# A GpSimd queue for the weight pieces, and later steps for the softmax reciprocals

**Trace summary.** How to read it: one execution, slowest core, us unless ns; L and a number is a source line. 1 busy time by engine, 2 the same in 40 slices (tenths; PEclk the granted TensorE clock), 3 DMA queues, 4 the chain that set the end, 5 groups by cost and what they waited for, 6 DMA issues and landing times.

```text
span 3593.2 us, 49092 instructions; the slowest of 8 cores (3552.0 to 3593.2 us)
## 1 busy us (share of the span) xinstructions
PE 3276.9 (91%) x18148; PEld 1362.2 (38%) x18148; DVE 1504.5 (42%) x2067; ACT 919.3 (26%) x1021; POOL 212.5 (6%) x318
## 2 busy tenths in 40 slices
PE   5898888887888778599999999999999999999999
PEld 2332222232322222144444444444444444444444
DVE  3445554664566456222233333346666651111111
ACT  5244444443444345400022222210000000000000
POOL 0000000000000000000011111111111110000000
PEclk9889999998999889799999999999999999999999
DMA  8236663666366645542244444544454444333321
GB/s 229 65 88 152 145 151 84 157 156 141 91 156 163 139 105 161 100 130 97 84 167 182 173 176 166 182 149 172 171 183 172 172 168 137 116 119 100 106 74 50
DMA packets 202985, 496.56 MB, mean 138 GB/s; under 512 B 75136, under 2 KB 116480, under 8 KB 173952
## 3 DMA queue, kind: packets, MB, share of 16 engines
q1 hardware_dynamic: 173600, 400.90, 35.4%
q0 software_dynamic: 23968, 82.86, 10.8%
q10 hardware_dynamic: 5184, 9.67, 0.8%
HBM read 453.74 MB, written 57.41 MB: 142 GB/s over the span
## 4 chain that ended last, share of the span: by engine, by line
PE 73%; DMA 13%; DVE 6%; issue 4%; SPq 4%; ACT 1%; DVEq 0%; POOL 0%; ACTq 0%; POOLq 0%
PE PP L681 34%; PE PP L700 17%; PE PP L650 6%; PE R L531 6%; DMA RB<-rec_d 4%; PE R L538 4%; SPq L284 3%; DMA rec_d<-rec 3%; PE CX L599 2%; PE psA L572 2%; DMA GST<-w 2%; DMA sum_d<-SUMS 1%; DMA bv_s<-bv 1%; DMA rsm<-sum_d 1%; DVE RAW L753 1%
## 5 line engine op out<-in xcount | busy, mean ns | idle before, releaser
L681 PE MATMUL PP<-XNT,T 128*128 128x512 bf16 x5632 | 1215.9, 379 | 1.8 <-DVE SOUT L904 1.8
L681 PEld LDWEIGHTS PP<-XNT,T 128*128 128x128 fp8e4 x5632 | 550.9, 98 | 666.3 <-issue 2.2
L700 PE MATMUL PP<-W3R,HL 128*128 128x512 fp8e4 x2816 | 607.9, 379 | 1.1 <-DVE HIDS L937 1.1
L531 PE MATMUL R<-XNT,WQK 128*128 128x512 bf16 x2048 | 516.4, 399 | 14.6 <-DVE RAW L753 11.7
L480 ACT ACTIVATE PB<-psA,negm 128x1024 bf16<-128x1024 f32 x320 | 329.2, 1029 | 736.4 <-PE psB L572 704.0
L700 PEld LDWEIGHTS PP<-W3R,HL 128*128 128x128 bf16 x2816 | 275.5, 98 | 333.6 <-issue 1.6
L599 PE MATMUL CX<-PB,VB 128*32 128x512 bf16 (+3 forms) x2560 | 195.4, 383 | 206.3 <-DVE SUMS L813 175.0
L937 DVE TENSOR_TENSOR HIDS<-PP,SIG 128x512 bf16<-128x512 f32 x176 | 121.7, 692 | 620.4 <-PE PP L681 620.4
L497 ACT ACTIVATE SIG<-PP 128x512 bf16<-128x512 f32 x176 | 105.1, 597 | 1021.4 <-PE PP L681 1021.4
L480 ACT ACTIVATE PB<-psB,negm 128x1024 bf16<-128x1024 f32 x320 | 326.9, 1022 | 0.0
L531 PEld LDWEIGHTS R<-XNT,WQK 128*128 128x128 bf16 x2048 | 187.5, 101 | 314.8 <-issue 158.3
(11 more groups left out here) (74 smaller groups left out, 1674.9 us busy)
## 6 DMA issues: line engine op xcount, KB each, us to landing
WST<-w SPq DMA_DIRECT2D x176, 1024.0 KB, 6.0
GST<-w SPq DMA_DIRECT2D x176, 512.0 KB, 5.1
hid_d<-HIDS POOLq DMA_DIRECT2D x176, 128.0 KB, 2.6
HL<-hid_d SPq DMA_DIRECT2D x7, 2816.0 KB, 13.1
XB<-x SPq DMA_DIRECT2D x16, 1024.0 KB, 12.5
WQK<-wqk POOLq DMA_DIRECT2D x32, 512.0 KB, 10.9
SWP<-RAW SPq DMA_DIRECT2D x512, 32.0 KB, 2.3
RB<-rec_d SPq DMA_DIRECT2D x128, 128.0 KB, 3.8
```

The lines of the kernel that those rows point to most:

```text
L531: t = e.matmul(bank[:, :], WQK[p % 2][:, w + dt * 128:w + dt * 128 + 128], XNT[:, dt * L + n * 512:dt * L + n * 512 + 512], start=(dt == 0 ...
L681: t = e.matmul(PP[u % 4][:, w * 512:(w + 1) * 512], T8[ht % 2][:, c:c + 128], XNT[:, dt * L + lb * 512:dt * L + lb * 512 + 512], start=(dt ...
L700: return e.matmul(PP[n % 4][:, q * 512:(q + 1) * 512], HL[j % 3][:, h * 256 + (lt % 2) * 128:h * 256 + (lt % 2) * 128 + 128], W3R[:, o:o + ...
```

**Old kernel.**

| | before |
|---|---|
| median of 3 runs | 3598.88 us (3591.84 to 3956.79) |
| the profiled execution: own time, span | 3594.85 us, 3593.2 us |
| spans of the 8 cores | 3552.0 to 3593.2 us |
| TensorE busy (share of the span), instructions | 3276.9 us (91%), 18148 |
| VectorE busy | 1504.5 us (42%) |
| ScalarE busy | 919.3 us (26%) |
| chain that ended last | PE 73%, DMA 13%, DVE 6%, issue 4%, SPq 4% |

**Reference program.**

```python
xn = _layernorm(x)                       # x: (8, 2048, 2048), one item for each core
s = attn(xn)                             # 32 heads of 64, rope, causal softmax, then wo
g = _silu(ffn(xn))                       # hidden = sigmoid(x w1') * (x w2'), then w3'; h = 5632
x = x + s * g

def _quantize(w):                        # applied to w1, w2, w3
    gamma = jnp.mean(jnp.abs(w))
    return jnp.clip(jnp.round(w / (gamma + EPS)), -1.0, 1.0)
```

**Patch.**

- The 176 loads of GST are issued by GpSimd and no longer by SyncE. GpSimd goes through the steps in the same loop, with its own weight loads and roots.
- The sums are inverted 6 steps after a block's end (before: 5), written to rec_d at 7 (6), spread to RB at 8 (7), multiplied at 10 (8), and the context is stored at 11 (9). SUMS and rsm have two buffers and CTXS three; the semaphores of these transfers are split by parity.
- The norm products (nq, nk, b1, b2) stand in the middle of a projection that uses the other bank R, and no longer between two projections.
- In the layer norm neither TensorE nor VectorE waits for all constants: each waits for the one it reads. bv is loaded a quarter at a time, TAB's first load is issued by GpSimd, and the second pair's WQK waits for the eighth normalised tile.

```diff
...
+RING, BANK, BEFORE = [], [], []
+_last, _next = [-1, -1], 0
+
+
...
+def _item(kind, p, a, norm=None):
+
+    global _next
+    b, _next = _next, 1 - _next
+    if norm is None:
+        r = _use(kind, p, a, b)
+        _follow(r)
+        return [(r, 0, DT)]
+    rn = _use(norm[0], norm[1], 0, 1 - b)
+    r = _use(kind, p, a, b)
+    _follow(r)
+    _follow(rn)
+    return [(r, 0, DT // 2), (rn, 0, 1), (r, DT // 2, DT)]
...
+PRE[LT - 1] += (_item("q", 0, 3) + _item("k", 0, 3) + _item("V", 0, 10, ("nq", 0)) + _item("V", 0, 11, ("nk", 0))
+                + _item("V", 0, 12, ("b1", 0)) + _item("V", 0, 13, ("b2", 0)) + _item("V", 0, 14)
+                + _item("V", 0, 15))
...
+    _n, _g, _k = _p + 1, _p // 4 + 1, (_p % 4) * 4
+    seq = [_item("q", _n, 0), _item("q", _n, 1), _item("q", _n, 2), _item("q", _n, 3), _item("k", _n, 0),
+           _item("k", _n, 1, ("nq", _n)), _item("k", _n, 2), _item("k", _n, 3)]
     if _v:
-        seq += [("V", 0), ("nk", 0), ("V", 1), ("b1", 0), ("V", 2), ("b2", 0), ("V", 3)]
-    else:
-        seq += [("nk", 0), ("b1", 0), ("b2", 0)]
+        seq += [_item("V", _g, _k, ("nk", _n)), _item("V", _g, _k + 1, ("b1", _n)),
+                _item("V", _g, _k + 2, ("b2", _n)), _item("V", _g, _k + 3)]
...
-    bv = sb("bv_s", [128, D], BF16)
+    bv = [sb(f"bv_s{i}", [128, 512], BF16) for i in range(2)]
+    sums1 = sb("SUMS1", [128, 512], F32)
...
-    rsm = sb("rsm", [128, 16], F32)
+    rsm = sb("rsm", [128, 32], F32)
...
-    CTXS = [at(f"CTXS{i}", [128, 512], F32, 172032 + i * 2048) for i in range(2)]
-    SUMS = at("SUMS", [128, 512], F32, 176128)
+    CTXS = [at(f"CTXS{i}", [128, 512], F32, o) for i, o in enumerate((172032, 174080, 153600))]
+    SUMS = [at("SUMS0", [128, 512], F32, 176128), sums1]
...
             b = BLOCK_END.get(s - 3)
             if b is not None:
                 e.wait_ge(v_sev, b + 1)
                 e.dma_start(out=sum_d.ap()[b % 2:b % 2 + 1, :].rearrange("a (g c) -> (a g) c", g=4),
-                            in_=bass.AP(SUMS, 0, [[32 * 512, 4], [1, 512]])).then_inc(h_1, 16)
+                            in_=bass.AP(SUMS[b % 2], 0, [[32 * 512, 4], [1, 512]])).then_inc(h_1[b % 2], 16)
             b = BLOCK_END.get(s - 4)
             if b is not None:
-                e.wait_ge(h_1, 16 * (b + 1))
-                if b >= 1:
-                    e.wait_ge(v_ra, b)
-                e.dma_start(out=bass.AP(rsm, 0, [[16, 128], [4, 4], [1, 4]]),
-                            in_=bass.AP(sum_d, (b % 2) * 2048, [[4, 128], [512, 4], [1, 4]])).then_inc(h_2, 16)
-            b = BLOCK_END.get(s - 6)
+                e.wait_ge(h_1[b % 2], 16 * (b // 2 + 1))
+                if b >= 2:
+                    e.wait_ge(v_ra, b - 1)
+                e.dma_start(out=bass.AP(rsm, (b % 2) * 16, [[32, 128], [4, 4], [1, 4]]),
+                            in_=bass.AP(sum_d, (b % 2) * 2048, [[4, 128], [512, 4], [1, 4]])).then_inc(h_2[b % 2], 16)
+            b = BLOCK_END.get(s - 7)
...
-            b = BLOCK_END.get(s - 7)
+                            in_=bass.AP(rec, (b % 2) * 8, [[16, 128], [4, 2], [1, 4]])).then_inc(h_3[b % 2], 16)
+            b = BLOCK_END.get(s - 8)
             if b is not None:
-                e.wait_ge(h_3, 16 * (b + 1))
+                e.wait_ge(h_3[b % 2], 16 * (b // 2 + 1))
...
+            b = BLOCK_END.get(s - 11)
...
-            if s - 1 in GAM and GAM[s - 1] + 2 < NG:
-                load_g(GAM[s - 1] + 2)
-            if s == SPP - 4:
-                e.wait_ge(p_tr, 2 * LT)
-                load_g(0)
-                load_g(1)
...
-        e.dma_start(out=cb[:, :], in_=cb_in.ap()).then_inc(l_c, 16)
-        e.dma_start(out=cf[:, :], in_=cf_in.ap()).then_inc(l_c, 16)
-        e.dma_start(out=bqk[:, :], in_=bqk_in.ap()).then_inc(l_c, 16)
-        e.dma_start(out=TAB[:, :], in_=rope_in.ap()[0:128, :]).then_inc(l_tab, 16)
+        e.dma_start(out=cb[:, :], in_=cb_in.ap()).then_inc(l_cb, 16)
+        e.dma_start(out=bqk[:, :], in_=bqk_in.ap()).then_inc(l_bq, 16)
+        e.dma_start(out=cf[:, :], in_=cf_in.ap()).then_inc(l_cf, 16)
...
-            bank = R[r % 2]
+            bank = R[BANK[r]]
             if a == 0:
-                if r >= 2:
-                    e.wait_ge(v_ring, r - 1)
+                if BEFORE[r] >= 0:
+                    e.wait_ge(v_ring, BEFORE[r] + 1)
...
-        e.wait_ge(l_c, 48)
+        e.wait_ge(l_cb, 16)
...
-            b = BLOCK_END.get(s - 8)
+            b = BLOCK_END.get(s - 10)
             if b is not None:
-                e.wait_ge(h_4, 32 * (b + 1))
+                e.wait_ge(h_4[b % 2], 32 * (b // 2 + 1))
                 if b >= 2:
                     q = b - 2
                     e.wait_ge(s_ctx[q % 4], 16 * (q // 4 + 1))
-                e.tensor_tensor(CTXO[b % 2][:, :], CTXS[b % 2][:, :], RB[:, :], ALU.mult).then_inc(v_scl, 1)
+                e.tensor_tensor(CTXO[b % 2][:, :], CTXS[b % 3][:, :], RB[:, :], ALU.mult).then_inc(v_scl, 1)
             b = BLOCK_END.get(s - 2)
             if b is not None:
                 e.wait_ge(p_pv, s - 1)
+                if b >= 3:
+                    e.wait_ge(v_scl, b - 2)
+                e.tensor_copy(CTXS[b % 3][:, :], CX[:, :]).then_inc(v_cev, 1)
                 if b >= 2:
-                    e.wait_ge(v_scl, b - 1)
-                e.tensor_copy(CTXS[b % 2][:, :], CX[:, :]).then_inc(v_cev, 1)
-                if b >= 1:
-                    e.wait_ge(h_1, 16 * b)
-                e.tensor_copy(SUMS[:, :], SM[:, :]).then_inc(v_sev, 1)
-            b = BLOCK_END.get(s - 5)
+                    e.wait_ge(h_1[b % 2], 16 * (b // 2))
+                e.tensor_copy(SUMS[b % 2][:, :], SM[:, :]).then_inc(v_sev, 1)
+            b = BLOCK_END.get(s - 6)
             if b is not None:
-                e.wait_ge(h_2, 16 * (b + 1))
+                e.wait_ge(h_2[b % 2], 16 * (b // 2 + 1))
                 if b >= 2:
-                    e.wait_ge(h_3, 16 * (b - 1))
+                    e.wait_ge(h_3[b % 2], 16 * (b // 2))
...
-        e.wait_ge(l_c, 48)
         mean(0)
...
         def load_wv(g):
+            e.dma_start(out=bv[g % 2][:, :], in_=bass.AP(bv_in, g * 512, [[0, 128], [1, 512]])).then_inc(l_bv, 16)
...
+        def load_g(c):
+            if c >= 2:
+                e.wait_ge(v_gam, c - 1)
+            src = (w1_in, w2_in)[c // (2 * HT)]
+            r = (c % (2 * HT)) // 2
+            e.dma_start(out=GST[c % 2][:, :],
+                        in_=src.ap()[r * 128:(r + 1) * 128, (c % 2) * 1024:(c % 2) * 1024 + 1024]
+                        ).then_inc(l_g[c % 2], 16)
+
         load_wv(0)
         load_wqk(0)
-        e.dma_start(out=bv[:, :], in_=bass.AP(bv_in, 0, [[0, 128], [1, D]])).then_inc(l_bv, 16)
+        e.dma_start(out=TAB[:, :], in_=rope_in.ap()[0:128, :]).then_inc(l_tab0, 16)
+        e.wait_ge(v_xn, 8)
         load_wqk(1)
         root(0)
...
+        for s in range(NS):
+            p = s // SPP
+            if s % SPP == 0:
+                if p + 2 < NP:
+                    e.wait_ge(p_ring, USE["k", p, 3] + 1)
+                    load_wqk(p + 2)
...
+            if s == SPP - 4:
+                e.wait_ge(p_tr, 2 * LT)
+                load_g(0)
+                load_g(1)
+            for r in ENDS[s]:
+                if RING[r][0] == "b1":
+                    root(RING[r][1])
+            if s in GAM and GAM[s] + 2 < NG:
+                load_g(GAM[s] + 2)
...
```

More of the change, by code:

```diff
@@ L32, with _use, _follow @@
 MASKS_TO = {s: n + 1 for n, s in enumerate(DIAG)}
-RING = []
+RING, BANK, BEFORE = [], [], []
+_last, _next = [-1, -1], 0
+def _use(kind, p, a, bank):
+    RING.append((kind, p, a))
+    BANK.append(bank)
+    BEFORE.append(-1)
+    return len(RING) - 1
+def _follow(r):
+    BEFORE[r] = _last[BANK[r]]
+    _last[BANK[r]] = r
+def _item(kind, p, a, norm=None):
[10 more added lines that the diff above has]
+    return [(r, 0, DT // 2), (rn, 0, 1), (r, DT // 2, DT)]
 PRE = {}
-def _use(kind, p, a):
-    RING.append((kind, p, a))
-    return len(RING) - 1
 for _lt in range(LT):
@@ L46 @@
     if _lt >= 1 and _lt % 4 == 0:
-        PRE[_lt] += [_use("q", 0, _lt // 4 - 1), _use("k", 0, _lt // 4 - 1)]
+        PRE[_lt] += _item("q", 0, _lt // 4 - 1) + _item("k", 0, _lt // 4 - 1)
     if 1 <= _lt <= 10:
[L49 to L52, removed]
+        PRE[_lt] += _item("V", 0, _lt - 1)
+PRE[LT - 1] += (_item("q", 0, 3) + _item("k", 0, 3) + _item("V", 0, 10, ("nq", 0)) + _item("V", 0, 11, ("nk", 0))
+                + _item("V", 0, 12, ("b1", 0)) + _item("V", 0, 13, ("b2", 0)) + _item("V", 0, 14)
+                + _item("V", 0, 15))
 FILL = {s: [] for s in range(NS)}
@@ L58, with ends_of @@
     _v = _p < 12
-    seq = [("q", 0), ("q", 1), ("q", 2), ("q", 3), ("k", 0), ("nq", 0), ("k", 1), ("k", 2), ("k", 3)]
+    _n, _g, _k = _p + 1, _p // 4 + 1, (_p % 4) * 4
+    seq = [_item("q", _n, 0), _item("q", _n, 1), _item("q", _n, 2), _item("q", _n, 3), _item("k", _n, 0),
+           _item("k", _n, 1, ("nq", _n)), _item("k", _n, 2), _item("k", _n, 3)]
```

(124 more changed lines are left out.)

**Predicted.** No engine is full from 320 to 1480 us, so order is the limit. Savings of 115 + 10 + 15 + 15 = 155 us off 3599 give 3444 us, stated as 3450, between 3385 and 3545.

**After the run.** Run time went down by 3.8%.

The kernel now takes 3457.4 us (median, 3454.65 to 3457.97) against 3595.4 us before on the same chip, a ratio of 0.962 with a 95% interval of 0.9602 to 0.9639: 3.8% faster, about 137 us. The kernel before took 3593, 3609 and 3626 us (means) on the three chips of this study, so an experiment is judged by its ratio to the kernel before on its own chip, and a difference of ratios is turned into us with 3593. The changed kernel itself ran on the first chip alone; where a plain difference of times says something else than the ratio, both are given.

The account below looks back on a forecast made before the run.

Parts of the forecast that it names:

- part of the lateness is made in SyncE's queue, which stood 161 us at the release of w1 and w2 pieces: Attention, 320 to 1480 us: SyncE's queue stood 161.2 us at the release of GST pieces, the sums' transfers behind them.
- 115 us of TensorE's wait for the copies go: Attention block ends: of TensorE's 161.7 us wait for VectorE's copy of CX and SM, 115 us would go.
- norm products in mid-projection are worth perhaps 10 us: Norm products moved into the middle of a projection: perhaps 10 us saved.
- a clock of 0.92 to 0.93 gives 15 us: 320 to 1480 us: TensorE's 944 us of work at clock 0.92 to 0.93, for 0.91, would be 15 us shorter.
- 15 us of the first 175 us: the wait of 27.9 us for the last constant and that of 4.7 us for bv go: First 175 us: both waits go, but x tiles must land and TensorE is busy 118 us; 15 us counted.
- The way to the other side: GST lands later through GpSimd; 2 us more at each of 176 pieces, ending near 3790 us; slower by over 2%: 0.06.

**Why the prediction was right, and where its terms were off.**

It was right: 3450 us was forecast, between 3385 and 3545, and 3457 us was measured, 3.8% faster.

**The main cause.** At a block's end the softmax sums go to HBM and back, twice, and VectorE, which works in program order, came to each landing too early, stood there, and was late with the next copy of the accumulators that TensorE needs free. The change moved VectorE's first use of them from 5 to 6 steps after the block's end and its second from 8 to 10. With the old steps put back in the changed kernel, all else kept, the time was 1.003 of the kernel before: the gain was gone. With the later steps and their buffers alone, the kernel before took 0.9717 (0.9679 to 0.9755) of its time, which is 102 of the 137 us, or 69 us by the plain times, which come from different chips; some 4 us of it come ahead of attention, as that kernel also loads bv in quarters. VectorE's waits for these transfers were 230 us before, 78 us after, 57 us with this part alone, and 252 us with the old steps back, for the loads of the sums (rsm) and of their inverses (RB) together.

**The step "part of the lateness is made in SyncE's queue, which stood 161 us at the release of w1 and w2 pieces".** The wait was real, but freeing the queue was worth little: with these loads put back on SyncE the ratio was 0.9645 for 0.962, that is 9 us (24 us by the plain times; two runs, no interval). Against a kernel on the same chip that differs in the layer norm alone, attention took 10.0 us more (1259.3 for 1249.3 us). So the 161 us were largely time that the queue had to spare: with these waits back, 124.7 us of them, little was lost. In the changed kernel the queue stands 287 us at another producer, the copy of the projections ahead of the swaps, for 176 us before.

**The step "115 us of TensorE's wait for the copies go".** That was too much: the wait fell from 175.0 to 104.4 us over attention, by 70.6 us. By the account above it is largely VectorE's waits handed on to TensorE, and while the sums gave back 151 us of these, the pieces of w1 and w2 took 44 us more (41.9 to 86.2 us).

**The step "norm products in mid-projection are worth perhaps 10 us".** It was too low. TensorE's waits at the two projection banks were 26.3 us before and are under 1 us. With the products between the projections again, and all else changed, the banks cost 42.4 us and the ratio rose by 0.0115, or 41 us, about 20 us either way; attention took 40.8 us more than on the same chip with the products in mid-projection. The part is worth more once the sums no longer hold TensorE up, because the wait at the banks then shows: 44.5 us with the later steps alone.

**The step "a clock of 0.92 to 0.93 gives 15 us".** It was too low too: the same matmuls took 34 us less in attention, at 0.93 for 0.89, on the slowest core of each kernel, and about 29 us less as a mean over the eight. Some of the 34 us is luck of the core: the slowest core before was one of two at 0.84 and 0.85 from 175 to 320 us, where the other six had 0.93 to 0.96.

**The step "15 us of the first 175 us: the wait of 27.9 us for the last constant and that of 4.7 us for bv go".** The first scores came 7.8 us earlier on the slowest cores and 5.6 us earlier as a mean over the eight (163.1 for 168.7 us), and it was not the larger wait that gave them. With the waits for the constants put back in the changed kernel, the first scores came at 163.1 us on the slowest core and 161.3 us in the mean, no later than without them. What fits is bv, loaded a quarter at a time: the kernel before with this and the later steps alone, which do not act ahead of attention, had its first scores at 163.5 us, 164.3 us in the mean, though on another chip. There VectorE still waited for the constant bqk, but 22.4 us for 27.9 us, and no longer 4.7 us for bv.

The 27.9 us bought an early start that was lost again. In the changed kernel the first tile of the layer norm was normalised 13 us earlier (19.3 for 32.6 us), the eighth 7 us (70.0 for 77.1 us), the ninth under 1 us (84.5 for 85.3 us), and the last one 1.3 us later (129.2 for 127.9 us). Between the eighth and the ninth VectorE stood 6.6 us for the swapped halves of a rotated piece. The change also holds back the load of the second pair's weights to the eighth tile, and it was issued at 71.9 us, beside these transfers. On the four cores of the changed kernel where the longest of these waits was 4.9 to 6.6 us the first scores came at 165.6 to 166.8 us, on the four where it was 1.6 to 2.5 us at 159.2 to 160.8 us; in the three kernels that load these weights at the start it was at most 1.4 us on any core. That the held-back load makes the wait is likely by this, but it was not undone by itself.

**The way to the other side, that w1 and w2 pieces land later through GpSimd's queue.** They landed in 5.9 us for 5.1 us before (medians), but the queue made little of it: 5.9 us through GpSimd and 5.7 us through SyncE, the rest being equal. The Trainium skill, DMA: Bandwidth & Descriptors, Specifications, puts the first byte at about 1 us on GpSimd's path and 0.6 us on SyncE's; the measured 0.2 us has the same sign, but is less than the spread of the kernels that load through GpSimd (5.4 to 5.9 us). The wait for the pieces did double, from 41.9 to 86.2 us, but not through the queue: with SyncE loading them and the later steps alone it was 93.5 us, with landings of 5.7 us and shorter steps.

So a sum of 155 us met 137 us with terms that erred both ways: the wait for the copies 44 us too high, the start 7 us too high (by the slowest cores), the clock 19 us too low, the banks 15 us too low by the two traces. The parts don't add: undone one at a time the later steps, the place of the norm products and the freed queue cost 147, 41 and 9 us by the ratios, some 200 us in all, more than the change gave. That the sum came within 18 us of the measured gain is thus in part luck.

**What to carry to other kernels.**

When an engine that works in order stands at a transfer, compare the whole trip (issue, what is issued ahead of it in the same queue, landing) with the number of steps between its start and its use; here one such trip took 16 us from the copy of the sums to the use of what came back, which stands three steps behind the copy, and a later use of each trip, with a buffer to hold the older block, was worth 2.8%. A long wait in a DMA queue is no gain in store: ask whether what stands behind it is late for anyone. And take the parts of a change apart in both ways, one undone and one alone, since a part can be worth nothing until another has cleared the way: with the old steps, the other parts of this change gave nothing (1.003 of the kernel before).

**What the runs showed of the hardware.**

The trip of 8 KB to HBM and back was longer than its landings suggest. The load that brings the sums back (rsm) landed in 3.0 us (median) before and in 3.2 us with the old steps put back in the changed kernel. But in one trip of the latter it took 7.5 us, with eight swaps issued around it, and from the start of the copy of the sums to the addition of what came back 16.3 us went by: 2.4 us for four swaps issued ahead of the store, 4.5 us for the store, 7.5 us for the load, and the rest for the copies ahead of them.

The clock did not simply follow the gaps. On the slowest cores 95 us less idle time in attention came with 34 us less for the same matmuls. But on the slowest core before, the granted clock stood at 0.81 in every stretch of 25 us from 150 to 275 us, with TensorE busy for 93 to 98% of each; in the changed kernel it was 1.00 in the same stretches, with TensorE busy for 91 to 100%. What set it to 0.81 there is open.
